# Half of the x transposes of an attention stage moved from TensorE to VectorE

## The edit

From batch 1 on, the second half of x (p = 1) is loaded during the batch before by 16 DMAs in blocks of 32 elements. VectorE transposes its 32x32 blocks from `x_in` into the PSUM banks that TensorE wrote: two transposes ahead of the second z remainder, one ahead of the third and one ahead of the fourth. ScalarE and VectorE split each block group at the same places. The first half is transposed by TensorE from the residual rows, and its own load is gone. The scores take the half with p = 0 first. Batch 0 transposes both halves on TensorE as before.

```diff
+    X_BESIDE_Z = ((), (0, 1), (2,), (3,))
...
-            def load_half(b, p, after):
-                h = half(p)
-                sp.wait_ge(tr_done, after + 1)
-                sp.dma_start(x_in_flat, x_v[b][:, h * JH * D:(h + 1) * JH * D]).then_inc(ld_x, 16)
+            def load_blocks(b, s):
+
+                h = half(1)
+                rows = A["x"][b].rearrange("(s k j) (c a i) -> s a k (j c) i", s=4, k=32, a=4, i=32)[s]
+                for a in range(4):
+                    sp.dma_start(x_in_flat[32 * a:32 * a + 32, s * D:(s + 1) * D].rearrange("k (q i) -> k q i", i=32),
+                                 rows[a][:, h * JH * DC:(h + 1) * JH * DC, :]).then_inc(ld_xb, 16)
...
             load_residual(1)
+            sp.wait_ge(tr_done, TR(0, 7) + 1)
+            for k in range(4):
+                load_blocks(1, k)
...
-                store_gate_row(made - 1)
-                load_half(b, 1, TR(b, 3))
-                load_gate_row(made - 1)
-                if b < B - 1:
-                    load_half(b + 1, 0, TR(b, 7))
+                gate_row(made - 1)
...
                 for n in range(made, J * b):
                     gate_row(n)
+                    if b < B - 1 and n > made:
+                        if n == made + 1:
+                            sp.wait_ge(tr_done, TR(b, 7) + 1)
+                        load_blocks(b + 1, n - made - 1)
...
# ScalarE
             def z_split(b, k0):
                 for c in range(DC):
-                    if k0 == 0 and c == 1:
+                    if k0 == 0 and b:
+                        for k in X_BESIDE_Z[c]:
+                            x_hi(b, 1, k)
+                    elif k0 == 0 and c == 1:
                         x_split(b, 1)
...
# VectorE
+            def x_block_transpose(b, c):
+                dve.wait_ge(ld_xb, 16 * 16 * b)
+                dve.wait_ge(tr_lo, TR(b, c) + 1)
+                nc.vector.transpose(tr_bank(TR0 + DC + c).rearrange("p (t s k) -> p t s k", t=JH, s=4),
+                                    x_in[:].rearrange("p s (t c i) -> p t s c i", t=JH, c=DC)[:, :, :, c, :]
+                                    ).then_inc(tr_done, 1)
...
             def z_split(b, k0, h0):
                 for c in range(DC):
-                    if k0 == 0 and c == 1:
+                    if k0 == 0 and b:
+                        for k in X_BESIDE_Z[c]:
+                            x_block_transpose(b, k)
+                        for k in X_BESIDE_Z[c]:
+                            x_lo(b, 1, k)
+                    elif k0 == 0 and c == 1:
                         x_split(b, 1)
...
# TensorE
             def transpose_x(b, p, first):
-                pe.wait_ge(ld_x, 16 * (2 * b + p + 1))
+                if b:
+                    pe.wait_ge(ld_x1[b % 2], 16 * (b // 2 + 1))
+                else:
+                    pe.wait_ge(ld_x, 16 * (p + 1))
...
                         op = nc.tensor.transpose(tr_bank(TR0 + DC * p + c)[:, t * P:(t + 1) * P],
-                                                 x_in[:, t, c * P:(c + 1) * P], ident[:])
+                                                 (tile(b, JH * half(p) + t) if b else x_in[:, t, :])[:, c * P:(c + 1) * P],
+                                                 ident[:])
...
             def z_tiles(b, p):
...
-                    if p == 0 and t == 1:
+                    if b == 0 and p == 0 and t == 1:
                         transpose_x(b, 1, False)
...
             def scores(b, i):
...
-                for k in range(2):
+                for k in (1, 0):
```

More of the change, by code:

```diff
@@ L211, in gate_bank @@
             return ps[:, 1 if n >= L and (L - n) % 2 else 5, :]
+        ld_xb = sem("ld_xb")
         ld_wqk = [sem(f"ld_wqk{i}") for i in range(2 * DC)]
@@ L422, in gate_row @@
                 load_gate_row(n)
-            load_half(0, 1, TR(0, 3))
+            sp.wait_ge(tr_done, TR(0, 3) + 1)
+            sp.dma_start(x_in_flat, x_v[0][:, half(1) * JH * D:(half(1) + 1) * JH * D]).then_inc(ld_x, 16)
             sp.dma_start(wv2_raw[:], A["Wv"][D:2 * D, :].rearrange("(c p) e -> p c e", p=P)).then_inc(ld_wv2, 16)
@@ L428, in _ @@
             sp.dma_start(crow_dram, crow4[:]).then_inc(crow_stored, 16)
-            load_half(1, 0, TR(0, 7))
             sp.wait_ge(u_ok, 1)
@@ L532, in _, with x_hi @@
                 tr_split(k, (wqT_hi, wkT_hi)[k % 2][:, k // 2, :])
+            def x_hi(b, p, c):
+                h = half(p)
+                act.wait_ge(tr_done, TR(b, DC * p + c) + 1)
+                hi(xT_hi[:, c, h * SH:(h + 1) * SH], tr_bank(TR0 + DC * p + c), tr_hi)
             def x_split(b, p):
-                h = half(p)
                 for c in range(DC):
-                    act.wait_ge(tr_done, TR(b, DC * p + c) + 1)
-                    hi(xT_hi[:, c, h * SH:(h + 1) * SH], tr_bank(TR0 + DC * p + c), tr_hi)
+                    x_hi(b, p, c)
             x_split(0, 0)
@@ L714, in _, with x_lo @@
             nc.vector.tensor_copy(condT[:].rearrange("p c b -> p (c b)"), misc_ps[:, 0:DC * B]).then_inc(misc_ok, 1)
+            def x_lo(b, p, c):
+                h = half(p)
+                dve.wait_ge(tr_hi, TR(b, DC * p + c) + 1)
+                lo(xT_lo[:, c, h * SH:(h + 1) * SH], tr_bank(TR0 + DC * p + c),
+                   xT_hi[:, c, h * SH:(h + 1) * SH], tr_lo)
             def x_split(b, p):
-                h = half(p)
                 for c in range(DC):
-                    dve.wait_ge(tr_hi, TR(b, DC * p + c) + 1)
-                    lo(xT_lo[:, c, h * SH:(h + 1) * SH], tr_bank(TR0 + DC * p + c),
-                       xT_hi[:, c, h * SH:(h + 1) * SH], tr_lo)
+                    x_lo(b, p, c)
+            def x_block_transpose(b, c):
[4 more added lines that the diff above has]
+                                    ).then_inc(tr_done, 1)
             def m_split(k):
@@ L1361, in scores @@
                     pe.wait_ge(exp_done, b * J + i)
-                for k in range(2):
+                for k in (1, 0):
                     for c in range(DC):
-                        if i % JH == 0 and k == 0:
+                        if i % JH == 0 and k:
                             pe.wait_ge(out_free, OUT(b, (15 if i else 0) + c) + 1)
```

## The program it belongs to

```python
# x: (4, 1024, 512), cond: (4, 512); D = 512, 16 experts, F = 1024
X = concatenate([broadcast(cond), x], -1)
Q2 = x @ Wq2 + bq2;  K2 = x @ Wk2 + bk2;  V = X @ Wv + bv
A = softmax(Q2 @ K2.T / sqrt(D)) - alpha * softmax(Q1 @ K1.T / sqrt(D))   # Q1, K1: the same row for all tokens
x = x + A @ V
# then a hashed mixture of 16 experts on x mixed with its previous row:
# h = square(relu(xk @ w_key[e])); y = h @ w_value[e]; x = x + sigmoid(xr @ w_recept.T) * y
```

## Where the time went without the edit

| | |
|---|---|
| time, median of 3 runs | 1038.88 us (1037.11 to 1038.96) |
| profiled execution: its own time, its span | 1038.96 us, 1037.2 us |
| granted clock of TensorE, mean | 0.997 of full speed |
| PE (matmuls) | 1020.9 us busy, 98% |
| PEld (weight loads) | 870.5 us, 84% |
| DVE (VectorE) | 720.7 us, 69% |
| ACT (ScalarE) | 549.9 us, 53% |
| POOL (GpSimd) | 520.9 us, 50% |
| x_in<-in_x loads | 8 of 1024 KB, median 5.2 us to landing |

### Its profile

How to read it: one execution, slowest core, us unless ns; L and a number is a source line. 1 busy time by engine, 2 the same in 40 slices (tenths; PEclk the granted TensorE clock), 3 DMA queues, 4 the chain that set the end, 5 groups by cost and what they waited for, 6 DMA issues and landing times.

```text
span 1037.2 us, 15553 instructions
## 1 busy us (share of the span) xinstructions
PE 1020.9 (98%) x5276; PEld 870.5 (84%) x5276; DVE 720.7 (69%) x934; ACT 549.9 (53%) x964; POOL 520.9 (50%) x422
## 2 busy tenths in 40 slices
PE   8999999999999999999999999999999999999997
PEld 6778878888888888888888888799999999999995
DVE  5786485468575477576467576688888878888873
ACT  4336465346464355454355455376666566666563
POOL 0073355456356365356374478534555444455544
PEclk9999999999999999999999999999999999999999
DMA  7700022411142411143301153799999999999973
GB/s 248 262 20 1 21 74 100 162 41 64 54 170 103 171 34 54 56 177 109 132 28 46 61 166 121 232 287 248 241 271 260 241 263 274 238 261 267 247 223 40
DMA packets 160377, 157.27 MB, mean 152 GB/s; under 512 B 73784, under 2 KB 123448, under 8 KB 158280
## 3 DMA queue, kind: packets, MB, share of 16 engines
q1 hardware_dynamic: 149928, 129.33, 41.7%
q0 software_dynamic: 10400, 27.31, 10.6%
HBM read 115.42 MB, written 41.21 MB: 151 GB/s over the span
## 4 chain that ended last, share of the span: by engine, by line
PE 83%; DVE 4%; issue 1%; DMA 1%; ACT 1%; POOL 0%; SPq 0%; POOLq 0%; DVEq 0%; ACTq 0%
PE ps L1260 27%; PE ps L1262 27%; PE ps L1261 27%; PE ps L1301 1%; DVE xr_part L879 1%; DMA xk_slots<-xk,row_idx 0%; DVE pT_lo L707 0%; DMA xrow<-xk_slots 0%; DVE xr_part L876 0%; DVE ps L855 0%; DVE x L837 0%; PE ps L1391 0%; SPq L452 0%; DVE prob_t L929 0%; DVE neg_max L922 0%
## 5 line engine op out<-in xcount | busy, mean ns | idle before, releaser
L707 DVE TENSOR_TENSOR wu_lo<-w_raw,wu_hi 128x1024 fp32r<-128x1024 f32 x128 | 188.0, 1497 | 26.4 <-ACT wu_hi L522 25.8
L1221 POOL TENSOR_TENSOR h_lo<-hsq,h_hi 128x512 fp32r<-128x512 f32 x64 | 99.3, 1552 | 173.8 <-DVE hsq L1037 173.8
L558 ACT ACTIVATE ps<-prob_t 32x256 f32<-32x256 f32 x368 | 139.3, 379 | 24.0 <-DVE prob_t L929 19.7
L1260 PE MATMUL ps<-xe_hi,wu_hi 128*128 128x256 f32 x512 | 145.6, 284 | 2.4 <-DVE xe_lo L986 2.4
L1262 PE MATMUL ps<-xe_hi,wu_lo 128*128 128x256 f32 x512 | 145.6, 284 | 0.0
L1261 PE MATMUL ps<-xe_lo,wu_hi 128*128 128x256 f32 x512 | 145.6, 284 | 0.0
L522 ACT ACTIVATE wu_hi<-w_raw 128x1024 fp32r<-128x1024 f32 x128 | 129.7, 1047 | 0.0
L592 ACT ACTIVATE prob<-ps,neg_max 128x1024 f32<-128x1024 f32 x32 | 35.7, 1117 | 134.3 <-DVE neg_max L922 134.3
L662 ACT ACTIVATE relu<-ps 128x512 f32<-128x512 f32 x64 | 38.3, 599 | 124.0 <-PE ps L1262 124.0
L1260 PE MATMUL ps<-v_hi,pT_hi 128*128 128x512 f32 x256 | 101.7, 397 | 0.2
L1260 PEld LDWEIGHTS ps<-xe_hi,wu_hi 128*128 128x128 f32 x512 | 99.0, 193 | 3.4 <-issue 2.8
(11 more groups left out here) (189 smaller groups left out, 2368.6 us busy)
## 6 DMA issues: line engine op xcount, KB each, us to landing
w_raw<-in_L_cond_w_key SPq DMA_DIRECT2D x64, 512.0 KB, 7.4
w_raw<-in_L_cond_w_value SPq DMA_DIRECT2D x64, 512.0 KB, 5.7
g_row<-gate_slots SPq DMA_DIRECT2D x16, 514.0 KB, 5.3
x_in<-in_x SPq DMA_DIRECT2D x8, 1024.0 KB, 5.2
x<-in_x SPq DMA_DIRECT2D x4, 2048.0 KB, 9.0
out<-x SPq DMA_DIRECT2D x4, 2048.0 KB, 9.4
xrow<-xk_slots SPq DMA_DIRECT2D x64, 128.0 KB, 6.0
gate_rows<-xr SPq DMA_DIRECT2D x25, 256.0 KB, 2.0
```

The source lines that it names most:

```text
L558: op = nc.scalar.activation(out, in_, ACT.Copy)
L707: tt(out, in_, hi_part.bitcast(F32), ALU.subtract).then_inc(done, 1)
L1221: tt(h_lo[:, 2 * g:2 * g + 2, :].rearrange("p f n -> p (f n)"), hsq[:, g % 2, :], h_hi[:, 2 * g:2 * g + 2, :].rearrange("p f n -> p (f n)" ...
L1260: nc.tensor.matmul(out, l_hi, r_hi, start=start, stop=False)
```

## A guess before measuring

TensorE, busy for 98% of the span, was taken as the bound: 1.75 us of queue time less a 0.5 us wait left 1.25 us a batch, 3.8 in all, giving 1035.0 us, range 1033.2 to 1037.4.

## Timing with the edit

The edit hardly moved the run time (-0.34%).

| | before | after |
|---|---|---|
| time, median of 7 runs | 1038.83 us | 1035.47 us |
| lowest and highest | 1037.11, 1038.96 | 1033.84, 1036.46 |
| span of the profiled execution | 1037.2 us | 1033.4 us |
| granted clock of TensorE, mean | 0.997 | 0.997 |

The ratio of the times is 0.9966 with a 95% interval of 0.9956 to 0.9976: the change makes the kernel 3.4 us faster.

The account below looks back on a forecast made before the run.

Parts of the forecast that it names:

- queue time of TensorE: From batch 1 on, removing 16 transposes between the first and second z tile saves 1.75 us a batch, 5.3 in three.
- new wait: At the first scores, the fourth z remainder ends at 13.4 but is wanted at 12.9: TensorE waits 0.5 us.
- The rival in the forecast: VectorE's strided read makes each transpose take 1.5 us; waits of 3.3 us a batch, 1043.5 us; chance of slower 0.06.
- The step that failed: Behind the attention stage: later consumers keep their slack and the expert stage starts earlier by the same amount, 3.8 us.

## Afterwards

### Why the prediction was right, and where a step missed

The change took the transposes of half of x, in three of four batches, from TensorE to VectorE, and 1035.0 us were forecast; it measured 1035.47 us against 1038.83, a ratio of 0.9966 (0.9956 to 0.9976).

**The main cause is queue time of TensorE, the engine that is busy for 98% of the span.** In each changed batch 16 transposes leave its queue. They and the two odd pitches behind them held it for 1.75 us, as forecast, and 1.45 are left after a new wait of 0.30. From the start of batch 1 to the start of batch 2 it was 157.51 us before and 156.06 us after. With only these transposes put back, and the new loads and the new order of the scores kept, it was 157.51 us again. So the loads, which move 3.1 MB less, have no part in the 1.45 us a batch. Three batches give 4.35 us, and 0.5 to 0.9 of them are lost at the entry into the expert stage, as told below: 3.4 to 3.9 us are left, and 3.4 us were measured, 4.0 in a second set of runs (1034.84 against 1038.80). 

In whole times the proof is weaker than in the batches. With the transposes put back the kernel took 1037.14 us, and 1036.49 in the second set, only 1.7 us more than the changed kernel in either. In its two traces the entry into the expert stage is 1.9 us shorter than in the changed kernel's, and TensorE's clock does not fall behind it, so that the experts take 359.9 us and not 361.3 to 361.4. What in its edit makes the entry shorter is not shown.

**The new wait is where it was forecast and smaller.** VectorE's last transpose and its split stand ahead of the fourth z remainder (the lo part of the last z tile), which the first scores need. A wait of 0.5 us was forecast, with that remainder's end at 13.4 us after the first z matmul; it ended at 13.07, and TensorE lost 0.30 us. The end was put too late mostly because VectorE's transposes and remainders were added with their full durations of about 0.73 us, while back to back they start 0.66 us apart. In return the wait cost more than the remainder's lateness, which was 0.14 us: TensorE started 0.05 us behind its end, and its next pitch was 0.11 us too long. With each transpose one remainder earlier the gap was gone and a batch 0.32 us shorter, and the kernel took 1033.93 us: the wait came from that place in VectorE's order.

**The strided read of the blocks cost nothing.** The rival in the forecast was that the strided read makes a transpose take 1.5 us, which gave 1043.5 us. The transposes took 0.72 us, and the one that was already in the kernel, with a source in plain order, 0.73. The danger itself was real: with each of them done twice, in 1.4 to 1.5 us, TensorE waited 1.0 us ahead of the fourth z tile and 1.75 us ahead of the fourth group of the scores, and the kernel took 1046.55 us, slower than before.

On the Trainium skill, page "VectorE: DVE Perf Modes", section "The three transpose paths": it says that VectorE transposes only blocks of 32x32, where TensorE makes the full 128x128. This case agrees: x has to be loaded in rows of 32 elements for it, by 16 transfers of 64 KB a batch (2.5 us each to landing). The same page of the Trainium skill, section "Rules for kernel authors", sends a 128x128 transpose with a target in PSUM to TensorE. Here the measurement decides otherwise: TensorE was busy for 98% of the span, and a batch was 1.45 us shorter without these transposes.

**The step that failed is that the expert stage would start earlier by the whole gain of the attention stage.** VectorE took the last attention tile 4.57 us earlier, but the experts' first matmul came only 3.69 us earlier. The last indirect store of the expert rows landed after 5.93 us instead of 5.09, and TensorE waited 3.3 us at the entry instead of 2.4. In a second trace of either kernel the landing came back (5.93 and 5.18), and about half of the loss: from VectorE's last attention tile to the experts' first matmul it was 21.42 us against 20.95, 0.47 longer, where the first traces have 21.76 against 20.88, 0.88 longer. With TensorE's transposes put back the store landed after 4.22 and 4.20 us, which is a part of why that kernel's time, 1037.14 us, was below before although its batches were as long. Why the landing differs is open: it goes with a load of instructions that falls into the 5 us from the store's start or does not, and no run took that load away. The two misses, a gain of 0.2 us a batch more than forecast (0.6 in three) and 0.5 to 0.9 us lost at the entry, cancel for the most part by luck, so the forecast of the time was closer than its parts.

### What to carry to other kernels

On the engine that bounds the kernel, price a removed operation by how long it holds the queue, from start to start, up to the first regular pitch behind it. Then walk through the other engines' turns between two of its fixed points, at their pitch, and ask of each result when it is wanted: here 0.3 us of wait was left, and moving the same operations into idle time one step earlier removed it. A gain in one stage is worth at the end only what the next entry lets through; look at what the transfers at the stage border do before adding it up.

### What the runs showed of the hardware that was not expected

- The granted clock of TensorE fell behind the wait at the entry into the expert stage in some executions of one and the same kernel: in two traces of the kernel before it was 0.68 of full speed over 4 us in one and 1.00 in the other, after waits of 2.4 and 2.5 us. A mean of 0.68 is a mix of the two levels, 1.2 and 2.4 GHz: in that trace the experts' first matmuls start 0.12 us apart, then 0.21 for a while, then 0.12 again. The expert stage took 361.3 to 361.4 us in the four traces with such a fall and 359.9 us in the four without, so a fall goes with 1.5 us more, nearly half of this change's gain. After waits of 1.4 and 1.0 us it did not fall; after waits of 2.4 to 3.3 us it fell in four of six traces.
- An indirect store of the same size, at the same place in the program, landed after 4.2, 5.1 or 5.9 us, by the kernel, and within 0.1 us the same in the second trace that three of the kernels have.
- VectorE's transpose of 128x512 fp32 from SBUF into PSUM took 0.72 us with the source read in strided runs of 32 elements, and 0.73 us for the transpose that the kernel had before, whose target is written in such runs.
